# A vision-transformer block: SiLU as one ScalarE lookup, a new bank plan and order in the feed-forward, and the attended rows' centring folded into Wo

**Profile.** One profiled execution on the slowest core, in us unless ns is written; L12 is line 12 of the kernel. 1 busy time (PEld: TensorE's weight loads), 2 busy tenths in 40 slices (PEclk: granted clock), 3 DMA queues, 4 the chain that ended last, 5 costly groups with the idle time before them and its releaser, 6 DMA issues.

```text
span 94.0 us, 1565 instructions
## 1 busy us (share of the span) xinstructions
PE 83.8 (89%) x544; PEld 64.7 (69%) x544; DVE 57.1 (61%) x165; ACT 46.3 (49%) x100; POOL 16.9 (18%) x20
## 2 busy tenths in 40 slices
PE   5998999979979999999999869977996998899980
PEld 4765668557748988798789458736874875577750
DVE  3956232348747755577315069985937799699710
ACT  5633669588097365672375807476461262640000
POOL 7700590005089500000000000000505000000000
PEclk9999999999999999999999999999999999999999
DMA  0889960350540000002000020000000000000101
GB/s 22 248 231 335 395 289 0 79 91 0 123 54 0 0 3 7 0 1 55 4 7 0 3 53 0 0 0 0 0 7 0 0 0 0 3 0 0 57 0 57
DMA packets 4407, 5.00 MB, mean 53 GB/s; under 512 B 1648, under 2 KB 3504, under 8 KB 4272
## 3 DMA queue, kind: packets, MB, share of 16 engines
q1 hardware_dynamic: 4400, 4.91, 17.9%
HBM read 3.57 MB, written 0.27 MB: 41 GB/s over the span
## 4 chain that ended last, share of the span: by engine, by line
PE 67%; DVE 17%; ACT 7%; issue 5%; DVEq 0%; ACTq 0%
PE PS L1186 11%; PE PS L941 10%; PE PS L1063 8%; PE PS L1042 7%; PE PS L1052 4%; PE PS L999 3%; PE PS L961 3%; PE PS L990 2%; PE PS L1139 2%; ACT lnv L437 2%; PE PS L1149 2%; ACT rstd L440 2%; DVE flat L718 2%; PE PS L994 2%; PE PS L1174 1%
## 5 line engine op out<-in xcount | busy, mean ns | idle before, releaser
L941 PE MATMUL PS<-zeros 128*128 128x256 f32 (+2 forms) x62 | 18.1, 404 | 1.2 <-DVE zeros L587 1.2
L941 PEld LDWEIGHTS PS<-zeros 128*128 128x128 f32 x62 | 12.2, 213 | 2.8 <-DVE zeros L587 1.2
L1186 PE MATMUL PS<-hsc,weo_s 128*128 128x260 f32 x56 | 14.1, 384 | 0.0
L1186 PEld LDWEIGHTS PS<-hsc,weo_s 128*128 128x128 f32 x56 | 9.9, 190 | 2.5 <-DVE hsc L842 0.4
L842 DVE TENSOR_TENSOR hsc<-hid,PS 128x520 f32<-128x520 f32 x14 | 9.5, 691 | 2.5 <-PE PS L1174 1.5
L676 DVE TENSOR_REDUCE mx<-PS 65x8 f32<-65x520 f32 x8 | 5.6, 694 | 6.9 <-PE PS L1042 6.9
L396 POOL TENSOR_TENSOR hsp<-hid,cb_s 128x520 f32<-128x520 f32 x2 | 2.6, 1284 | 37.7 <-ACT cb_s L545 37.7
L478 ACT ACTIVATE prob<-prob 65x520 f32<-65x520 f32 x8 | 5.1, 637 | 8.6 <-DVE prob L681 8.6
L1063 PEld LDWEIGHTS PS<-v,probT 65*65 65x65 f32 x128 | 8.4, 139 | 0.9 <-ACT probT L494 0.8
L1063 PE MATMUL PS<-v,probT 65*65 65x17 f32 x128 | 8.6, 210 | 0.0
L1139 PE MATMUL PS<-flat,win_s 128*128 128x260 f32 x32 | 8.3, 393 | 0.3 <-DVE hid L827 0.3
(11 more groups left out here) (140 smaller groups left out, 142.3 us busy)
## 6 DMA issues: line engine op xcount, KB each, us to landing
weo_s<-weo SPq DMA_DIRECT2D x1, 1024.0 KB, 7.6
qkv_c<-qkv_f SPq DMA_DIRECT2D x8, 97.5 KB, 3.5
wtok_s<-wtok SPq DMA_DIRECT2D x2, 256.0 KB, 4.1
x_s<-patches SPq DMA_DIRECT2D x2, 256.0 KB, 4.4
win_s<-win SPq DMA_DIRECT2D x1, 512.0 KB, 5.8
ctx_f<-ctx_c SPq DMA_DIRECT2D x8, 32.5 KB, 2.1
out<-o_s SPq DMA_DIRECT2D x2, 130.0 KB, 1.8
wqkvo_s<-wqkvo SPq DMA_DIRECT2D x1, 256.0 KB, 5.2
```

The costliest lines, as they stand in the source:

```text
L941: mm(bank(b, n), zeros[:, 0:EMB], zeros[:, 0:n], start=True, stop=True)
L1186: last = mm(bank(y_bank(h), HT), weo_s[:, e, k], src[:, k], start=False, stop=(e == EXPERTS - 1 and k == NK - 1))
```

**Old kernel.**

| | value |
|---|---|
| time, median of 3 runs | 95.71 us (95.65 to 96.25) |
| profiled execution | 95.81 us, span 94.0 us |
| TensorE matmul busy | 83.8 us (89%) |
| VectorE busy | 57.1 us (61%) |
| ScalarE busy | 46.3 us (49%) |
| GpSimd busy | 16.9 us (18%) |
| chain that ended last | PE 67%, DVE 17%, ACT 7%, issue 5% |

**Reference program.**

```python
h = concat([cls_tok, token_net(x)])                      # (8, 65, 128)
a = _layernorm(h)
out = context(a) @ Wo.T + bo + a                         # attention and its residual
h = h + (out - mu(out)) / sqrt(var(out) + LN_EPS) * gamma + beta
flat = layernorm(_layernorm(h)) * ln_scale + ln_bias
h_shared = _swiglu(flat @ shared_in_w.T)                 # silu(a) * b
h_expert = _swiglu(flat @ expert_in_w.T)
comb = ...    # one group by argmax, softmax in it, top 2 of its 4 experts, renormalised
routed = cnt @ expert_out_bias
for e in range(E):
    routed = routed + comb[:, e:e + 1] * (h_expert @ expert_out_weight[e].T)
return h + h_shared @ shared_out_w.T + shared_out_b + routed
```

**Patch.**

- SiLU is one ScalarE activation that reads PSUM. It needs another table, so three more table sets are loaded in the feed-forward (SiLU, logarithm and exponential, SiLU). VectorE keeps one multiplication per pair.
- The router of half 0 runs with none of the pairs' operations between; half 0's two first pairs are multiplied behind it. Half 0 takes its experts in the order 0, 1, 3, 2, 4, 5, 6, 7.
- Wo and its bias are multiplied by the centring matrix once, early (`cwo`, `cbo`). TensorE adds centred Wo's product to the centred residual in one bank; the VectorE addition `residual` goes. Half 0's centred rows are read from PSUM, without a copy.
- Pairs, broadcasts, variances and centred rows lie in other banks. Two of five matmuls on zeros in the route stretch go.

```diff
-SIG_CAP = 2.0 ** 63
 WARM = (5, 1)
 WARM_START = (1, 1, 2)
 WARM_REGROUP = 2
 WARM_KEYS = 1
-WARM_ROUTE = (3, 1, 1)
+WARM_ROUTE = (3,)
 WARM_TAIL = (1, 2)
 WARM_UNIT = (64, 128)
 POOL_EXPERTS = ((2, 5), ())
+EXPERT_ORDER = ((0, 1, 3, 2, 4, 5, 6, 7), (0, 1, 2, 3, 4, 5, 6, 7))
...
-        PAIR_SLOTS = (0, 1, 2, 0, 1, 0, 1, 0)
+        PAIR_BANKS = ((0, 1), (2, 3), (4, 5), (0, 2), (4, 5), (0, 2), (4, 5), (0, 2))
 
         def pair_banks(n):
-            return (2 * PAIR_SLOTS[n], 2 * PAIR_SLOTS[n] + 1)
+            return PAIR_BANKS[n]
 
         def cb_bank(e):
-            return 4 + e % 2
+            return (1, 3)[e % 2]
...
-            def norm_square(use, h, b):
-                act.wait_ge(s_cen[use], h + 1)
-                nc.scalar.activation(sq[:, use, h], bank(b, HT), ACT.Square).then_inc(s_sq[use], 1)
-                nc.scalar.copy(xc[:, use, h], bank(b, HT)).then_inc(s_xc[use], 1)
+            def attended_square(h):
+                act.wait_ge(s_cen[1], h + 1)
+                act.wait_ge(s_cwo, 2)
+                nc.scalar.activation(sq[:, 1, h], bank(att_bank(h), HT), ACT.Square, bias=cbo[:]).then_inc(s_sq[1], 1)
+                if h == 1:
+                    nc.scalar.activation(xc[:, 1, h], bank(att_bank(h), HT), ACT.Identity,
+                                         bias=cbo[:]).then_inc(s_xc[1], 1)
+
+            def hidden_square(h):
+                act.wait_ge(s_cen[2], h + 1)
+                nc.scalar.activation(sq[:, 2, h], bank(hid_bank(h), HT), ACT.Square).then_inc(s_sq[2], 1)
+                if h == 1:
+                    nc.scalar.copy(xc[:, 2, h], bank(hid_bank(h), HT)).then_inc(s_xc[2], 1)
...
+            act.wait_ge(s_cwo_mm, 1)
+            nc.scalar.copy(cwo[:], bank(NORM_BANK, EMB)).then_inc(s_cwo, 1)
+            nc.scalar.copy(cbo[:], PS[:, NORM_BANK, EMB:EMB + 1]).then_inc(s_cwo, 1)
...
-            def pair_sigmoid(h, q):
-                n = h * PAIRS + q
-                act.wait_ge(s_da, n + 1)
-                nc.scalar.activation(la[:, n % 2], da[:, n % 2], ACT.Ln).then_inc(s_la, 1)
-                act.wait_ge(s_la, n + 1)
-                if n >= 2:
-                    act.wait_ge(s_sa, n - 1)
-                nc.scalar.activation(ra[:, n % 2], la[:, n % 2], ACT.Exp, scale=-1.0).then_inc(s_ra, 1)
-
-            def pair_exp(h, q):
+            def pair_silu(h, q):
                 n = h * PAIRS + q
                 act.wait_ge(s_ab, n + 1)
-                if n >= 2:
-                    act.wait_ge(s_da, n - 1)
-                nc.scalar.activation(ea[:, n % 2], bank(pair_banks(n)[0], HT), ACT.Exp, scale=-1.0).then_inc(s_ea, 1)
+                if n >= PAIRS:
+                    act.wait_ge(s_hid, n - PAIRS + 1)
+                nc.scalar.activation(sa[:, n % PAIRS], bank(pair_banks(n)[0], HT), ACT.Silu).then_inc(s_sa, 1)
...
-            norm_rstd(2, 0, NORM_BANK, 1.0 + EPS)
-            pair_exp(0, 0)
-            pair_exp(0, 1)
+            norm_rstd(2, 0, ln_var_bank(2, 0), 1.0 + EPS)
             router_exp(0)
-            pair_sigmoid(0, 0)
-            pair_sigmoid(0, 1)
-            pair_exp(0, 2)
-            pair_exp(0, 3)
-            pair_sigmoid(0, 2)
+            nc.scalar.preload_act_table_set("silu_and_others")
+            pair_silu(0, 0)
+            pair_silu(0, 1)
+            pair_silu(0, 2)
+            attended_square(1)
             route_out(0)
-            norm_square(1, 1, NORM_BANK)
-            norm_rstd(1, 1, NORM_BANK)
-            pair_sigmoid(0, 3)
+            pair_silu(0, 3)
+            nc.scalar.preload_act_table_set("natural_log_exp_and_others")
             broadcast_out(0, POOL_EXPERTS[0][0])
-            norm_square(2, 1, NORM_BANK)
-            norm_rstd(2, 1, NORM_BANK, 1.0 + EPS)
+            norm_rstd(1, 1, ln_var_bank(1, 1))
+            hidden_square(1)
             broadcast_out(0, POOL_EXPERTS[0][1])
-            pair_exp(1, 0)
+            norm_rstd(2, 1, ln_var_bank(2, 1), 1.0 + EPS)
             router_exp(1)
-            pair_exp(1, 1)
-            pair_sigmoid(1, 0)
-            pair_sigmoid(1, 1)
-            pair_exp(1, 2)
+            nc.scalar.preload_act_table_set("silu_and_others")
+            pair_silu(1, 0)
+            pair_silu(1, 1)
+            pair_silu(1, 2)
+            pair_silu(1, 3)
             route_out(1)
-            pair_sigmoid(1, 2)
-            pair_exp(1, 3)
-            pair_sigmoid(1, 3)
...
-            def residual(h):
-                dve.wait_ge(s_o_mm, h + 1)
-                nc.vector.scalar_tensor_tensor(out=y[:, h], in0=bank(NORM_BANK, HT), scalar=cols_s[:, C_BO:C_BO + 1],
-                                               in1=n1[:, h], op0=ALU.add, op1=ALU.add).then_inc(s_y, 1)
-
             def attended_rows(h):
                 dve.wait_ge(s_rstd[1], h + 1)
-                dve.wait_ge(s_xc[1], h + 1)
-                nc.vector.tensor_tensor(z[:, h], xc[:, 1, h], rstd[:, 1, h], ALU.mult).then_inc(s_z, 1)
...
-            def sigmoid_sum(n):
-                dve.wait_ge(s_ea, n + 1)
-                if n >= 2:
-                    dve.wait_ge(s_la, n - 1)
-                nc.vector.tensor_scalar(da[:, n % 2], ea[:, n % 2], SIG_CAP, 1.0, ALU.min,
-                                        ALU.add).then_inc(s_da, 1)
-
-            def swiglu_in(n):
-                a = bank(pair_banks(n)[0], HT)
-                dve.wait_ge(s_ra, n + 1)
-                nc.vector.tensor_tensor(sa[:, n % 2], a, ra[:, n % 2], ALU.mult).then_inc(s_sa, 1)
-
-            def swiglu_out(n):
+            def gated_hidden(n):
                 h, q = n // PAIRS, PAIR_ORDER[n % PAIRS]
                 b = bank(pair_banks(n)[1], HT)
                 dve.wait_ge(s_sa, n + 1)
-                nc.vector.tensor_tensor(hid[:, h, q], b, sa[:, n % 2], ALU.mult).then_inc(s_hid, 1)
-
-            def swiglu(n):
-                swiglu_in(n)
-                swiglu_out(n)
+                nc.vector.tensor_tensor(hid[:, h, q], b, sa[:, n % PAIRS], ALU.mult).then_inc(s_hid, 1)
...
-            sigmoid_sum(0)
             router_ties(0)
-            sigmoid_sum(1)
             router_rank(0)
             router_top(0)
-            swiglu_in(0)
             router_norm(0)
-            swiglu_out(0)
             router_weights(0)
-            swiglu_in(1)
-            swiglu_out(1)
             dve.wait_ge(s_wtop, 1)
             route_columns(0)
-            sigmoid_sum(2)
             route_part0(0)
-            residual(1)
             route_part1(0)
             route_rest(0)
-            swiglu(2)
-            sigmoid_sum(3)
+            gated_hidden(0)
+            gated_hidden(1)
             expert_hidden(0, 0)
             expert_hidden(0, 1)
+            gated_hidden(2)
+            expert_hidden(0, 3)
 
             attended_rows(1)
             hidden_rows(1)
-            swiglu(3)
-            expert_hidden(0, 3)
             expert_hidden(0, 4)
+            gated_hidden(3)
             flat_rows(1)
+            expert_hidden(0, 6)
             router_logits(1)
             router_group(1)
             router_shift(1)
             router_compare(1)
-            sigmoid_sum(4)
+            expert_hidden(0, 7)
             router_ties(1)
             router_rank(1)
-            expert_hidden(0, 6)
             router_top(1)
-            sigmoid_sum(5)
+            gated_hidden(4)
             router_norm(1)
-            swiglu_in(4)
-            swiglu_out(4)
+            gated_hidden(5)
             router_weights(1)
             dve.wait_ge(s_wtop, 2)
             route_columns(1)
-            expert_hidden(0, 7)
             route_part0(1)
             route_part1(1)
             route_rest(1)
-            swiglu(5)
-            sigmoid_sum(6)
+            gated_hidden(6)
+            gated_hidden(7)
 
             expert_hidden(1, 0)
             expert_hidden(1, 1)
-            sigmoid_sum(7)
-            expert_hidden(1, 2)
-            swiglu(6)
-            swiglu(7)
-            expert_hidden(1, 3)
             result(0)
-            for e in range(4, EXPERTS):
+            for e in range(2, EXPERTS):
...
+            mm(bank(NORM_BANK, EMB), wqkvo_s[:, 3], center, start=True, stop=True)
+            mm(PS[:, NORM_BANK, EMB:EMB + 1], center, cols_s[:, C_BO:C_BO + 1], start=True, stop=True).then_inc(s_cwo_mm, 1)
+            keep_warm(WARM_REGROUP, 6)
...
-            def attend_out(h):
-                pe.wait_ge(s_ctxf[h], 16 * HI)
+            def attend_residual(h):
                 if h == 0:
                     pe.wait_ge(s_ctxc, 2)
                 else:
                     pe.wait_ge(s_route_step, 1)
-                mm(bank(NORM_BANK, HT), wqkvo_s[:, 3], ctx_f[:, h].rearrange("p i t -> p (i t)"), start=True,
-                   stop=True).then_inc(s_o_mm, 1)
-
-            def center_attended(h):
-                pe.wait_ge(s_y, h + 1)
-                norm_center(1, h, NORM_BANK, y[:, h])
+                mm(bank(att_bank(h), HT), center, n1[:, h], start=True, stop=False)
+
```

(154 more changed lines are left out.)

**Predicted.** TensorE, nearly always busy in the feed-forward but partly with zero matmuls and waits for the router and half 1's norm chain, was the bound; -2.3 - 0.9 - 0.6 + 0.3 = -3.5, 0.2 taken back, gave 92.4 us, range 91.0 to 94.0.

**Outcome.** Faster: a run takes 3.5% less time than it did.

The changed kernel takes 92.62 us, median of four runs (92.36 to 92.87), beside 95.93 us of the kernel before: ratio 0.965, 95% interval 0.961 to 0.969. The forecast was 92.4 us, 91.0 to 94.0.

The account below looks back on a forecast made before the run.

Parts of the forecast that it names:

- half 0's router ends near 60.4, and TensorE is then the limit, with transposes near 61.4: Half 0's routing: router ends near 60.4 instead of 62.19; after three zero matmuls and the fourth pair, transposes start near 61.4, not 62.5.
- 0.8 comes back if the overlap with GpSimd made half 1's flat rows slow: Half 1's flat rows: GpSimd's expert 5 scaling now runs ahead of them; 0.8 us returns if overlap made them take 1.27.
- the table load eats about half of half 1's lead: Half 1's norm chain: reciprocal root stands behind a 1.28 us table load, eating about half the lead; second centring 1.3 earlier.
- the gate logits 2.3: Start of half 1's feed-forward: its gate logits should start near 70.1, 2.3 us earlier.
- 0.6 of TensorE's waits behind the gate logits goes: Behind half 1's gate logits: some 0.6 us of TensorE's waits for pairs go, as SiLU frees banks sooner.
- the moved product: Half 1's gate logits: one expert product more (0.88 us) is already done before them, entered in the sum as -0.9.
- +0.3 for two early matmuls: Attention, ahead of the first scores: two early matmuls cost about 0.3 us, an estimate from half-size products.
- 0.2 taken back for collisions: Whole sum: 0.2 us of the forecast gain is taken back for collisions of the new order.

**Why the prediction was right, and where three of its terms were not.**

**Main cause.** From half 0's gate logits on, TensorE is the engine that sets the end, and the kernel became 3.3 us faster (ratio 0.965) because TensorE lost 1.74 us of waits and 1.29 us of work there; another 0.33 came off in the attention ahead of it. (The two halves of four images each are half 0 and half 1; the gate logits are TensorE's first product of a half's feed-forward.) Undone one at a time in the changed kernel, three things account for most of it: GpSimd's product moved away from half 1's flat rows, the normalised rows that go into the gate (0.85 us by the traces; 93.92 us measured when undone, where the changed kernel took 92.62), two zero matmuls dropped (0.74; 93.16), and the centring folded into Wo, which takes VectorE and a wait out of half 1's chain (0.73; 93.14 and 93.70). The SiLU lookup alone in the kernel before brings 0.75 (95.31 us against 96.33). These four add up to 3.07 of 3.04 us in the traces; but they were measured in two different kernels and never together, and the new banks and the new order of experts were not undone at all, so that they add is a hint and no proof. The new order leans on the lookup: with the old SiLU in the one placing that was tried the changed kernel takes 98.4 us, where the kernel before takes 96.33 on the same chip. 1.7 us of that is a fall of the granted clock to 0.50, which is 1.2 GHz, behind a stretch in which TensorE mostly waited.

**The step "half 0's router ends near 60.4, and TensorE is then the limit, with transposes near 61.4"** was right: 60.46 and 61.14. What shows the second half: with two multiplications put back between the router's steps the router ended 0.45 later and the time stayed (92.37 and 93.13 us). The last 0.45 of the router's lead is worth nothing here, since three zero matmuls and the fourth pair stand ahead of the transposes.

**The step "0.8 comes back if the overlap with GpSimd made half 1's flat rows slow"** was right, 1.27 to 0.41 us. With ScalarE's copy for GpSimd put back behind the reciprocal root, GpSimd ran from 70.20 to 71.48, the flat rows took 1.27 again and everything behind came 0.85 later. The Trainium skill, SBUF — State Buffer, section "SBUF: two separate sides", says that the port pair shared by VectorE and GpSimd is an exclusive lock: of a GpSimd instruction and a VectorE one that is in a two-port mode or has two inputs in SBUF, the first to start has it to its end, and the other is blocked. The traces agree: GpSimd's product started first, and the flat rows ended 0.15 us after it, in the kernel before and with the copy put back. A VectorE product that reads PSUM beside one SBUF tensor was not held, 0.70 us with and 0.69 without GpSimd at work.

**The step "the table load eats about half of half 1's lead"**, by which the second centring came 1.3 us earlier and the gate logits 2.3, named the wrong limit. The load ended at 63.70 and half 1's reciprocal root at 64.92; the attended rows were ready at 65.75. TensorE, behind three expert products, began the first of its two centring products only at 66.14 and took these rows in the second, at 66.58. So the second centring was 0.94 earlier (67.52 to 66.58), not 1.3, and the gate logits 1.80, not 2.3. With the lookup alone in the kernel before, the load does lie on the path: the routing transposes start 0.86 earlier there and half 1's gate logits not at all, since the load delays the reciprocal root by 0.75 and GpSimd's product then holds the residual rows (1.42 against 0.49). The Trainium skill, ScalarE: Activation LUTs, section "What ACT_TABLE_LOAD costs", puts a switch of tables at 1283 ns and 1380 ns of drain, 2.66 us in all. The trace shows the first and not the second: the load took 1.28 us and began 0.01 after the SiLU before it, and the next copy began 0.02 after its end. An estimate by the 2.66 us of the Trainium skill's page ScalarE: Activation LUTs: this load would have ended 1.38 later and the attended rows been ready near 67.1, about 0.5 us after TensorE took them.

**The term "0.6 of TensorE's waits behind the gate logits goes"** was mis-sized. Between half 1's gate logits and its first expert product TensorE waited 0.76 us before (10.16 less 9.40) and waits 0.77 after. SiLU frees the banks sooner, but the fourth pair now stands ahead of the routing transposes, and ScalarE does that pair's SiLU ahead of the routing copy, for which TensorE waits 0.62 us. This window is 1.17 us shorter, and of that the moved product and its broadcast make 0.99, near the 0.9 that was forecast for it.

**The term "+0.3 for two early matmuls"** stood alone where it should have had a counterpart. They make the scores start later (2.89 us after the second projection instead of 2.46, by the chain that ended last). But up to the gate logits the attention is 0.33 shorter (34.02 against 34.35), where I had it 0.3 longer. The fold repays its own two matmuls there (34.04 with it undone). The rest is in both, and 0.27 of it can be read from the rows: half 0's second variance starts 1.17 us after its centring instead of 1.44, because it waits for the square alone and no longer for the copy of the centred rows, which are now read from PSUM. Rows of TensorE and ScalarE before, then of TensorE after:

```profile
50.82 0.60 PE L1124 MATMUL PS<-z,center_gamma 128*128 128x260 f32 x2
52.26 0.68 PE L990 MATMUL PS<-sq,stats_s 128*128 128x260 f32 x2
```
```profile
51.46 0.39 ACT L432 ACTIVATE sq<-PS 128x260 f32<-128x260 f32 x1 [0.68 <-PE PS L1124]
51.74 0.37 ACT L433 COPY xc<-PS 128x260 f32<-128x260 f32 x1
```
```profile
51.10 0.60 PE L1102 MATMUL PS<-z,center_gamma 128*128 128x260 f32 x2
52.27 0.62 PE L963 MATMUL PS<-sq,stats_s 128*128 128x260 f32 x2
```

So the sum was near for a reason that is partly luck: 0.5 too much at the gate logits and 0.3 too much behind them (1.5 forecast, 1.17 measured), against 0.6 too little in the attention and 0.2 taken back for collisions.

**What to carry to other kernels.**

Shortening a chain on one engine is worth only the distance to the next limit: half 0's router became 1.7 us shorter, and the last 0.45 us of that were worth nothing, because TensorE's own work stood ahead. Before a lookup replaces an arithmetic form, look where its table loads fall (half 1's rows waited for TensorE's products in the new order; in the old one a load and GpSimd's product together cost the whole lead), and then where GpSimd's instructions fall: moving one small copy by one place cost or gave 0.85 us. Filler matmuls should be tried without as soon as the waits that they fill have gone.

**What the runs showed of the hardware.**

- These VectorE instructions with all inputs in SBUF, started while a GpSimd product ran, ended 0.15 to 0.29 us after it: 0.41 became 1.27 us (flat rows), 0.49 became 1.42 (residual rows of the kernel with the lookup alone), 0.43 became 0.72 (attended rows of the changed kernel). GpSimd's own 1.28 to 1.29 us did not change.
- A table load between two ScalarE instructions cost 1.28 us, with 0.01 us before it and 0.02 behind it.
- With the old SiLU in the changed kernel, TensorE's granted clock was 1.00 through a 3.72 us stretch with 2.44 us of idle time, 0.92 in the next 1.09 us of work and 0.50 (1.2 GHz) in the 2.00 us behind that; the same expert product then took 1.94 us instead of 1.04.
